# Attention of the first layer with rebuilt contexts, split feature projections and transposed residuals, in a two-layer kernel

### What is the reference?

```python
def softmax_kernel(x, proj, is_query):
    norm = x.shape[-1] ** (-0.25)
    ratio = proj.shape[0] ** (-0.5)
    xp = jnp.einsum('bhnd,md->bhnm', x * norm, proj)
    diag = jnp.sum(jnp.square(x), axis=-1, keepdims=True) * 0.5 * (norm * norm)
    if is_query:
        stab = jnp.max(xp, axis=-1, keepdims=True)
    else:
        stab = jnp.max(xp, axis=(-1, -2), keepdims=True)
    return ratio * (jnp.exp(xp - diag - stab) + EPS_K)
...
qp = softmax_kernel(q, proj, is_query=True)
kp = softmax_kernel(k, proj, is_query=False)
k_sum = jnp.sum(kp, axis=2)
denom = jnp.einsum('bhnm,bhm->bhn', qp, k_sum)
ctx = jnp.einsum('bhnm,bhnd->bhmd', kp, v)
out = jnp.einsum('bhnm,bhmd->bhnd', qp, ctx) / denom[..., None]
attn = out.transpose(0, 2, 1, 3).reshape(b, n, d) @ Wo.T + bo
x = layer_norm(video + attn, g2, be2)
ff = jax.nn.relu(x @ W1.T + b1) @ W2.T + b2
return layer_norm(x + ff, g3, be3)
# second layer, the gradient of a chunk:
grad_x = (HD * gxh - gxh.sum(-1, keepdims=True) - x_hat * (gxh * x_hat).sum(-1, keepdims=True)) / (HD * std)
```

### Which lines change?

1. Contexts: one bank in place of two. The features are now the moving side with 128 columns and a column of epsilon, and the values (32 columns of a group of four heads, or ones for the sums) are the weights, each group in its own 32 rows of the output. The epsilon of the keys comes in by adding the value sum times epsilon, on VectorE; then two transposes (`ctxT`) turn the contexts back, and each attend product has 36 columns, its own group's alone, where it had 144.
2. The epsilon of the queries moves from VectorE to ScalarE, and the step Q_FEATURES behind CONTEXT.
3. Both residual products with the identity become transposes that start the accumulation.
4. The scale 1/64 of the mean goes into the instruction that subtracts it.
5. Each projection of 128 rows and 512 columns becomes two of 64 rows and 256 columns (the projection matrix is block diagonal), in two banks.
6. The order strings are new, and a string gives the bank of each `begin`.

```diff
-        "ctx_mask": same.T.reshape(G, 128, D).transpose(1, 0, 2).reshape(128, G * D),
-        "head_sel": head_sel.reshape(G, 128, H0).transpose(1, 0, 2).reshape(128, G * H0),
+        "ctx_mask": (np.arange(128)[:, None] % M // DH == np.arange(128)[None, :] // M).astype(np.float32),
...
-(LN1_STATS, LN1, QKV, Q_SHIFT, K_MAX, STABLE, K_SHIFT, Q_FEATURES, K_FEATURES, CONTEXT, ATTEND, ATTN_T, PROJECT, LN2, FF1, FF2,
+(LN1_STATS, LN1, QKV, Q_SHIFT, K_MAX, STABLE, K_SHIFT, K_FEATURES, CONTEXT, Q_FEATURES, ATTEND, ATTN_T, PROJECT, LN2, FF1, FF2,
...
-    "PE": (("1010111010101010010101101010100110011100100010"),
...
+    "PE": (("0111110001010101110010101010101010011100100010"),
...
+BANKS = ("01234567012345662734560231734157630425176304251763042517603425176034251706342517064576457646756457647564757654"
...
+                b = int(BANKS[ring[0]])
...
-                    for t in range(T):
-                        b = begin(f"{name}{u}{t}_{p}")
-                        end(mm(bank[b], l[src][:, t * 128:(t + 1) * 128], proj_bd[:, :], start=True, stop=True), b)
+                    for n in range(2):
+                        two = [begin(f"{name}{u}{2 * n + r}_{p}") for r in range(2)]
+                        for t in (2 * n, 2 * n + 1):
+                            for r, b in enumerate(two):
+                                rows_r = slice(64 * r, 64 * r + 64)
+                                last = mm(bank[b][:, (t % 2) * 256:(t % 2 + 1) * 256], l[src][rows_r, t * 128:(t + 1) * 128],
+                                          proj_bd[rows_r, 256 * r:256 * (r + 1)], start=True, stop=True)
+                                if t % 2:
+                                    end(last, b)
...
+                    b = begin(f"ctxT{u}_{p}")
+                    ready(f"ctx{u}_{p}")
+                    for n in range(2):
+                        last = nc.tensor.transpose(bank[b][:, n * 128:(n + 1) * 128], l["y"][:, n, :], ident[:, :])
+                    end(last, b)
...
                     loaded(pe, "attn2")
-                    pe.wait_ge(S[f"k_feat_ready_{u}"], T * (p + 1))
+                    pe.wait_ge(S[f"k_exp_{u}"], T * (p + 1))
                     ready(f"v{u}_{p}")
-                    for half in range(2):
-                        b = begin(f"ctx{u}{half}_{p}")
-                        for g in (2 * half, 2 * half + 1):
-                            for t in range(T):
-                                last = mm(bank[b][:, (g % 2) * 256:(g % 2) * 256 + D + 1], l["ek"][:, t, g * 128:(g + 1) * 128],
-                                          l["v"][:, t, :], start=(t == 0), stop=(t == T - 1))
-                        end(last, b)
+                    b = begin(f"ctx{u}_{p}")
+                    for at, sums in ((0, False), (256, True)):
+                        for t in range(T):
+                            for g in range(G):
+                                rows_g = slice(32 * g, 32 * g + 32)
+                                last = mm(bank[b][rows_g, at:at + 129], ones[:, 0:32] if sums else l["v"][:, t, rows_g], l["ek"][:, t, g, :],
+                                          start=(t == 0), stop=(t == T - 1))
+                    end(last, b)
                 elif step == ATTEND:
                     for g in range(G):
                         ready(f"fq{u}{g}_{p}")
-                    ready(f"ctx{u}0_{p}")
-                    ready(f"ctx{u}1_{p}")
+                    ready(f"ctxT{u}_{p}")
                     for half in range(2):
                         b = begin(f"num{u}{half}_{p}")
                         for t in (2 * half, 2 * half + 1):
                             for g in range(G):
-                                last = mm(bank[b][:, (t % 2) * 256:(t % 2) * 256 + D + H0], l["qf"][:, g, t * 128:(t + 1) * 128],
-                                          l["ctx"][:, g, :], start=(g == 0), stop=(g == G - 1))
+                                at = (t % 2) * 256 + 36 * g
+                                last = mm(bank[b][:, at:at + 36], l["qf"][:, g, t * 128:(t + 1) * 128], l["ctx"][:, g, :], start=True, stop=True)
                         end(last, b)
...
-                        mm(o, l["hT"][:, t * 128:(t + 1) * 128], ident[:, :], start=True, stop=False)
+                        mm(o, l["hT"][:, t * 128:(t + 1) * 128], ident[:, :], start=True, stop=False, is_transpose=True)
                         last = mm(o, l["q2"][:, t * 128:(t + 1) * 128], w_o0[:, :], start=False, stop=True)
...
+                        mm(o, l["kT"][:, t * 128:(t + 1) * 128], ident[:, :], start=True, stop=False, is_transpose=True)
                         for f in range(NF):
-                            mm(o, l["big"][:, f, t * 128:(t + 1) * 128], w_2[:, f, :], start=(f == 0), stop=False)
-                        last = mm(o, l["kT"][:, t * 128:(t + 1) * 128], ident[:, :], start=False, stop=True)
+                            last = mm(o, l["big"][:, f, t * 128:(t + 1) * 128], w_2[:, f, :], start=False, stop=(f == NF - 1))
...
-                        src = filled(act, f"xk{u}{t}_{p}")
-                        nc.scalar.copy(l["ek"][:, t, :], src).then_inc(drained(f"xk{u}{t}_{p}"), 1)
+                        n, r = divmod(t, 2)
+                        src = filled(act, f"xk{u}{t}_{p}").rearrange("p (t f) -> p t f", t=2)
+                        nc.scalar.copy(l["ek"][:, 2 * n:2 * n + 2, 2 * r:2 * r + 2, 0:128], src.rearrange("p t (g f) -> p t g f", g=2)).then_inc(drained(f"xk{u}{t}_{p}"), 1)
...
+                elif step == Q_FEATURES:
+                    ready(act, f"kb{u}_{p}")
+                    for g in range(G):
+                        src = filled(act, f"fq{u}{g}_{p}")
+                        nc.scalar.activation(l["qf"][:, g, :], src, ACT.Identity, bias=EPS_K).then_inc(drained(f"fq{u}{g}_{p}"), 1)
+                    src = filled(act, f"ctxT{u}_{p}")
+                    nc.scalar.copy(l["ctx"][:, :, 0:32], src[:, 0:128].rearrange("p (g d) -> p g d", g=G))
+                    nc.scalar.copy(l["ctx"][:, :, 32:36], src[:, 128:256].rearrange("p (g h e) -> p g h e", g=G, e=DH)[:, :, :, 0]).then_inc(drained(f"ctxT{u}_{p}"), 1)
...
-                    for t in range(T):
-                        src = filled(dve, f"xq{u}{t}_{p}").rearrange("p (h m) -> p h m", h=H0)
-                        link(V.tensor_reduce(l["qmax"][:, t, :], src, AX, ALU.max))
-                        if t == 0:
+                    for k in range(T):
+                        n, r = divmod(k, 2)
+                        two, hr = slice(2 * n, 2 * n + 2), slice(8 * r, 8 * r + 8)
+                        src = filled(dve, f"xq{u}{k}_{p}").rearrange("p (t h m) -> p t h m", t=2, m=M)
+                        qm = l["qmax"][:, two, hr]
+                        link(V.tensor_reduce(qm, src, AX, ALU.max))
+                        if k == 0:
                             ready(dve, f"dq{u}_{p}")
-                        link(V.tensor_tensor(l["qmax"][:, t, :], l["qmax"][:, t, :], l["qd"][:, t, :], ALU.add))
-                        V.tensor_tensor(l["big"][:, t, :].rearrange("p (h m) -> p h m", h=H0), src,
-                                        l["qmax"][:, t, :].unsqueeze(2).broadcast_to([128, H0, M]), ALU.subtract)\
-                         .then_inc(drained(f"xq{u}{t}_{p}"), 1)
+                        link(V.tensor_tensor(qm, qm, l["qd"][:, two, hr], ALU.add))
+                        V.tensor_tensor(l["big"][:, two, 256 * r:256 * (r + 1)].rearrange("p t (h m) -> p t h m", m=M), src,
+                                        qm.unsqueeze(3).broadcast_to([128, 2, 8, M]), ALU.subtract).then_inc(drained(f"xq{u}{k}_{p}"), 1)
...
-                elif step == Q_FEATURES:
-                    for g in range(G):
-                        src = filled(dve, f"fq{u}{g}_{p}")
-                        V.tensor_scalar(l["qf"][:, g, :], src, EPS_K, None, ALU.add).then_inc(drained(f"fq{u}{g}_{p}"), 1)
-                elif step == K_FEATURES:
-                    for t in range(T):
-                        dve.wait_ge(S[f"k_exp_{u}"], T * p + t + 1)
-                        V.tensor_scalar(l["ek"][:, t, :], l["ek"][:, t, :], EPS_K, None, ALU.add).then_inc(S[f"k_feat_ready_{u}"], 1)
                 elif step == CONTEXT:
                     loaded(dve, "attn2")
-                    for half in range(2):
-                        src = filled(dve, f"ctx{u}{half}_{p}")
-                        for g in (2 * half, 2 * half + 1):
-                            o = (g % 2) * 256
-                            V.tensor_tensor(l["ctx"][:, g, 0:D], src[:, o:o + D], ctx_mask[:, g, :], ALU.mult)
-                            last = V.tensor_scalar(l["ctx"][:, g, D:D + H0], head_sel[:, g, :], src[:, o + D:o + D + 1], None, ALU.mult)
-                        last.then_inc(drained(f"ctx{u}{half}_{p}"), 1)
+                    src = filled(dve, f"ctx{u}_{p}")
+                    V.scalar_tensor_tensor(l["y"][:, 0, :], src[:, 0:128], src[:, 128:129], ctx_mask, ALU.add, ALU.mult)
```

(53 more changed lines are left out.)

43 lines of the change are left out of this document (19 added, 24 removed).

### Where does the old version spend its time?

The page is one execution under the profiler, slowest core; times in us unless marked ns, Lnnn a source line. Parts: engine busy times, 40 slices in busy tenths (PEclk is TensorE's granted clock), DMA queues, the critical chain, the costliest instruction groups (busy, mean ns, idle before and its releaser), DMA issues.

```text
span 1107.2 us, 26713 instructions
## 1 busy us (share of the span) xinstructions
PE 1022.7 (92%) x10760; PEld 779.8 (70%) x10760; DVE 887.5 (80%) x2153; ACT 640.4 (58%) x1196; POOL 347.9 (31%) x399
## 2 busy tenths in 40 slices
PE   6969999999999999989999999999999998899984
PEld 5457656578878776578878776578978775676863
DVE  3995547999879868998879868998879866988983
ACT  2422236587466466668466556577475546576753
POOL 0970001242332221242332221232433132445541
PEclk9879999999999999999999999998999998999997
DMA  8000010000000010000000010000000000000000
GB/s 321 1 1 1 1 39 1 2 2 2 2 1 2 11 39 2 1 2 1 2 11 2 11 39 1 1 2 1 1 2 12 1 20 11 2 2 11 3 1 20
DMA packets 15830, 16.35 MB, mean 15 GB/s; under 512 B 2013, under 2 KB 14301, under 8 KB 15325
## 3 DMA queue, kind: packets, MB, share of 16 engines
q1 hardware_dynamic: 15709, 14.66, 4.5%
HBM read 10.46 MB, written 2.10 MB: 11 GB/s over the span
## 4 chain that ended last, share of the span: by engine, by line
PE 46%; DVE 39%; ACT 7%; issue 5%; POOL 2%; DMA 1%; SPq 0%; DVEq 0%; POOLq 0%; ACTq 0%
PE ps L528 6%; PE ps L581 3%; PE ps L521 3%; PE ps L603 3%; PE ps L448 3%; PE ps L510 3%; PE ps L472 3%; DVE tmp L1065 2%; DVE gbase L1072 2%; DVE feats L961 2%; DVE tmp L1071 2%; PE ps L575 2%; PE ps L408 2%; PE ps L564 2%; PE ps L587 2%
## 5 line engine op out<-in xcount | busy, mean ns | idle before, releaser
L1263 POOL TENSOR_TENSOR gbase<-zhat,gamma 128x512 f32<-128x512 f32 x64 | 84.4, 1318 | 351.6 <-DVE scl L1059 344.8
L1271 POOL TENSOR_TENSOR zq_sqq<-zq_sqq,qinv 128x512 f32<-128x512 f32 x64 | 67.5, 1054 | 299.2 <-DVE qinv L1083 295.5
L740 ACT COPY w_sb<-ps 65x1024 f32<-65x1024 f32 x72 | 72.4, 1006 | 37.7 <-PE ps L581 33.9
L581 PEld LDWEIGHTS ps<-grad,k_sc 64*65 64x65 f32 x2048 | 67.8, 139 | 31.0 <-issue 20.0
L581 PE MATMUL ps<-grad,k_sc 64*65 64x64 f32 x2048 | 76.2, 225 | 7.9 <-DVE grad L1077 6.1
L528 PEld LDWEIGHTS ps<-w_sb,keys 65*64 65x64 f32 x2048 | 66.2, 139 | 19.6 <-issue 15.6
L528 PE MATMUL ps<-w_sb,queries 65*64 65x64 f32 x2048 | 74.3, 226 | 5.5 <-DVE zhat L1058 2.2
L528 PEld LDWEIGHTS ps<-w_sb,queries 65*64 65x64 f32 x2048 | 66.0, 139 | 18.7 <-issue 6.7
L528 PE MATMUL ps<-w_sb,keys 65*64 65x64 f32 x2048 | 73.4, 225 | 4.5 <-ACT keys L748 4.0
L564 PE MATMUL ps<-pack_ttt,h 128*128 128x512 f32 x128 | 73.2, 655 | 0.4 <-DVE zhat L1058 0.3
L1266 POOL TENSOR_TENSOR k_sc<-k_tok,scl 128x512 f32<-128x512 f32 x64 | 73.0, 1140 | 0.0
(11 more groups left out here) (238 smaller groups left out, 2559.5 us busy)
## 6 DMA issues: line engine op xcount, KB each, us to landing
x<-in_x SPq DMA_DIRECT2D x8, 256.0 KB, 3.8
xc<-x SPq DMA_DIRECT2D x16, 128.0 KB, 2.4
out_x<-xc SPq DMA_DIRECT2D x16, 128.0 KB, 2.4
pack_ttt<-in_ttt SPq DMA_DIRECT2D x1, 1216.0 KB
w_sb<-in_compose SPq DMA_DIRECT2D x1, 1024.0 KB, 7.4
keys<-in_gam_bet_rows SPq DMA_DIRECT2D x1, 1024.0 KB
pack_attn<-in_attn SPq DMA_DIRECT2D x1, 864.0 KB, 11.1
pack_expert<-in_expert SPq DMA_DIRECT2D x1, 792.0 KB, 12.6
```

Source lines behind the costliest of these rows:

```text
L581: last = mm(bank[2 * f + c][0:C, h * HD:(h + 1) * HD], k_sc[64 * c:64 * c + 64, HH * f + h, :], grad[64 * c:64 * c + 64, h, :], start=Fals ...
L740: nc.scalar.copy(w_sb[:, f, :, :, :].rearrange("p b h d -> p (b h d)"), ps[0:C, 2 * f:2 * f + 2, :].rearrange("p a c -> p (a c)")).then_in ...
L1263: P.tensor_tensor(gbase[:, cols], zhat[:, cols], gamma2[:, cols], ALU.mult).then_inc(S["g_hat"], 1)
L1271: P.tensor_tensor(heads(zq_hat[:, cols]), heads(zq_hat[:, cols]), per_head(qinv[:, hs]), ALU.mult).then_inc(S["zq_ready"], 1)
```

### How long did it take before?

| | before |
|---|---|
| time, median of 3 runs | 1102.25 us (1098.17 to 1103.19) |
| profiled execution, its own time | 1109.01 us |
| its span | 1107.2 us |
| TensorE busy | 1022.7 us (92%) |
| VectorE busy | 887.5 us (80%) |
| ScalarE busy | 640.4 us (58%) |
| GpSimd busy | 347.9 us (31%) |
| mean granted clock of TensorE | 0.964 of full |
| chain that ended last | TensorE 46%, VectorE 39%, ScalarE 7% of the span |
| VectorE, L970, epsilon of the keys | 16.1 us, 32 instructions |
| VectorE, L977 and L978, contexts masked | 10.5 and 13.9 us, 32 instructions each |
| VectorE, L1067, mean scale | 13.2 us, 64 instructions |
| TensorE, L481, residual of the feed-forward | 12.4 us, 64 records |

### What was expected?

TensorE, 241.54 of 250 us busy, was taken to bound the kernel up to the last stretch. Gains of 42, 8 and 3 us, less 6 for waits, gave 1102 - 53 + 6 = 1055 us, range 1036 to 1076.

### What happened to the run time?

The kernel now needs 3.4% less time.

| | before | after |
|---|---|---|
| time, median | 1102.72 us (1098.17 to 1103.55, 4 runs) | 1064.24 us (1062.69 to 1065.08, 4 runs) |
| ratio | | 0.9658, 95% interval 0.9628 to 0.9687 |
| profiled execution: time; span | 1109.01; 1107.2 us | 1062.69; 1060.9 us |
| TensorE busy | 1022.7 us | 981.0 us |
| VectorE busy | 887.5 us | 819.9 us |

What follows compares the result with a forecast made beforehand.

Steps and rivals of the forecast that it cites:

- The step that failed: Middle stretch: each microsecond of TensorE work removed shortens it nearly one for one, if VectorE falls too.
- Row halves of the projections: Projections on TensorE: row halves in two banks overlap, so 63.4 us falls to about 34, 29 saved.
- price of 37 ns for 64 columns: Projections: cost taken from existing 64-row products in row halves to two banks, 76.2/2048, against 62 ns before.
- Contexts: Contexts on TensorE, 30.3 us: 512 records in four column groups at 37 ns or less, 11 us saved.
- Attend and the new transposes: Attend products on TensorE: fewer columns save about 2 us, which the 16 new transposes take back.
- Residual transposes: Both residuals on TensorE: transposes at 141 ns replace identity products, 25 us becomes 9, 16 saved.
- VectorE: VectorE loses about 65 us: 19.8 on query epsilon, 16.1, 24.4 less some 6, and 13.2.
- ScalarE: ScalarE takes some 27 us more and has room for it.
- Stages: Gains by stretch: six batches in the middle 42 us, two in the lead-in 8, the last stretch 3.
- net of waits: Middle stretch: 6 us taken off the gain, since a stretch with both engines lighter shows more waits.
- its term: Last stretch: it holds no first stage and gains 3 us, from the mean scale alone.

### Why was the prediction right in its number and wrong in a step?

The forecast was 1055 us (1036 to 1076), the time 1064.24 us. Direction and range held; the gain was 38.5 us where 47 had been forecast. The step that failed is that each microsecond of TensorE work taken from the middle stretch (where the first layer of one pair runs beside the second layer of another) shortens it nearly one for one, because TensorE is busy for 97% of it.

- **Row halves of the projections** were to save 29 of the 56 us of TensorE's work that the forecast counted. The row fell from 63.4 to 41.0 us, 22.4. The forecast's own price of 37 ns for 64 columns gives 256 records of 256 columns 37.9 us and not the 34 that it used; the rest of the miss is that the records cost 160 ns each and not 148. The 22.4 us were worth nothing that could be measured: with whole projections in the changed kernel the time was 1063.53 us. The shorter work ends in waits for the engines that empty the banks (VectorE's subtraction, ScalarE's copy), and behind such gaps the granted clock falls to half, so the matmuls behind take longer. In the middle the clock took an estimated 28.1 us in the changed kernel, 12.7 with whole projections and 13.7 in the kernel before. That both come together is shown; that the gap is what lowers the clock is read from where they lie, and was not tested by filling the gaps. The Trainium skill's page "TensorEngine Tiling (Array Packing)", section "PSUM Bottleneck", says that after a 4x speed-up of TensorE the copy out of PSUM may become the bottleneck. The trace agrees in kind, at a smaller speed-up (63.4 to 41.0 us), with the idle time in front of the projections up from 1.7 to 9.2 us.
- **Contexts** were to save 11 us of TensorE's work and saved 9.7 (30.3 to 20.6). **Attend and the new transposes** were to cancel; they saved 1.3 us (34.7 to 30.2, and 3.2 new).
- **Residual transposes** were mis-sized: 16 us forecast, about 7 measured. The price of the transpose was about right, that of the product which it replaced was not. An identity product was taken at 12.5/32 = 0.39 us, its own duration with the overlap counted in, but the next product starts 0.22 us after it, and 0.11 us after a transpose; over 64 of them that is 7 us. The time agrees: without the transposes the changed kernel with whole projections took 6.9 us more, and in the kernel before they alone gave 6.6. So this part of TensorE's work counted about one for one, as far as intervals of some us let one say.
- **VectorE** was said only to have to fall too, and that by about 65 us; it fell by 67.6. It is the main cause that the runs leave. With passes that nobody reads, 32.4 us more busy time on VectorE alone, the changed kernel took 1089.74 us: 22.6 us more by its ratio. With 16.2 us less on VectorE alone, the kernel before was 14.7 us faster (8.7 to 20.6). Giving back the 23.7 us of TensorE's projections cost nothing measurable. VectorE's share of the chain that ended last fell from 39% to 22%. TensorE waits for VectorE's reads to free its banks, as in the 1.51 us wait behind the row halves, and being busy for 97% of a stretch does not make it the only limit.
- **ScalarE** was to take some 27 us more and took 14.2 (640.4 to 654.6), with 16.5 for the query epsilon; it had room for it, as forecast.
- **Stages**, by the two profiles: the middle was to lose 36 us net of waits and lost 30.5; the lead-in 8 and lost 2.3, at a clock down from 0.93 to 0.86; the last stage 3 and lost 13.5. There the forecast left out the order: it is worth some 9 us, and the mean scale about 5 (with the scale put back the last stage took 186.2 us, with the old order 189.0, where the change has 180.9). That the number came as close as it did is in part luck: what the last stage gained beyond its term made up for most of what the middle and the lead-in missed. The sum of the stages, 46.3 us, is larger than the gain in the medians because the profiled execution of the kernel before took 1109.01 us where the median was 1102.72.

The main cause of the measured outcome, as far as the runs show it, is the lighter VectorE: at the measured 0.7 us for one, its 67.6 us are an estimated 47 us, more than the 38.5 gained. Row halves and residual transposes are not needed for most of the gain: the changed kernel without both took 1070.44 us, 0.9694 of the kernel before, where the whole change has 0.9658. But that kernel still has 23.6 us less busy time on TensorE (999.1 beside 1022.7) beside 68.6 less on VectorE. So that TensorE's part of the contexts and attend products, some 11 us, had a share too is a rival that no run tested; what the contexts, the query epsilon on ScalarE and the new order hold each is not separated either. The contexts put back in the new order made a new wait of 47.5 us and 1167.41 us in all, which says nothing of their price. The new kernel with the old order in the middle, and the query epsilon moved alone, were not tried.

### What carries over to other kernels?

Where two engines are both above 80% in a stretch and hand banks to each other, test each one's load by itself (add passes that nobody reads to one of them) before counting a saving one for one; in this case one saving of the busier engine was worth nothing measurable and another about its full size. A faster burst on TensorE may be worth nothing if its readers cannot empty the banks as fast; look at the idle time in front of it and at the granted clock behind it. Price a product by the time from its start to the start of the next, not by its row divided by its count where two rows alternate: the overlap is then counted in both. An order of instructions can depend on the form of one step: with the old contexts in the new order TensorE stood for 47.5 us, while whole projections in it cost nothing. And a stage whose work no edit touches can gain from a new order, here some 9 us.

### What did the runs show of the hardware?

- Row halves to two banks: 16 records of 64 rows and 256 columns took 2.11 us, 16 of 128 rows 3.70, a factor of 1.75 in that place; over the kernel 41.0 and 64.7 us, a factor of 1.58. Four column groups of 32: 20.6 us for 512 records of 129 columns, 40 ns each, where 256 of full width took 118 each. The Trainium skill's page "TensorEngine Tiling (Array Packing)", section "Theoretical Speedup", gives up to 2 and up to 4; the case has 1.58 and 2.9 for one record.
- The same kernel's time follows the granted clock: of 18 runs of the kernel before on one chip the fastest took 1098.71 us at 0.972 and the slowest 1113.72 us at 0.959. The Trainium skill's page "TensorE: Matmul & The Clock Gate", section "What's actually happening", has the clock at full or half rate by how busy the array has lately been. The trace agrees: behind the wait of 1.51 us, at a granted clock of 0.60, 32 products took 1.98 us, and 1.15 at a clock of 1.00 in the kernel without that wait.
- An f32 transpose between products that accumulate into the same bank held TensorE for 0.11 us, an f32 product of the same size for 0.22. In rows of their kind transposes took 125 to 141 ns (16.0 us for 128 in the changed kernel, 18.0 before). A record's own duration, 0.27 us for the transpose, is no price, since the next record starts inside it.
- The epsilon pass on VectorE over 64 strided columns took 8.0 us for 32, where 512 columns took 16.1 in the kernel before. The same pass of 512 columns took 11.3 us in the kernel with the transposes alone, so the price of one pass is not firm.
